# Key-page lists loaded later, gathers in flight, masks on VectorE, and small moves between engines

**Profile.** How to read it: one execution, slowest core, us unless ns; L and a number is a source line. 1 busy time by engine, 2 the same in 40 slices (tenths; PEclk the granted TensorE clock), 3 DMA queues, 4 the chain that set the end, 5 groups by cost and what they waited for, 6 DMA issues and landing times.

```text
span 2062.0 us, 35942 instructions
## 1 busy us (share of the span) xinstructions
PE 1971.8 (96%) x12214; PEld 1677.1 (81%) x12221; DVE 1560.4 (76%) x3384; ACT 1315.9 (64%) x3796; POOL 942.1 (46%) x926
## 2 busy tenths in 40 slices
PE   4999999999999999979999999999999999999987
PEld 3777767888888887868888888888888888888774
DVE  3777765576667655658888888888888888888997
ACT  2676674445545544547777777776777777777785
POOL 1400003555566565665444454444554544444552
PEclk8999999999999999999999999999999999999999
DMA  6311101233323333312112121121211211212000
GB/s 205 125 53 47 52 1 72 79 117 112 128 97 104 118 96 80 117 43 84 33 42 74 31 83 32 33 82 32 83 33 33 83 31 34 85 32 82 24 29 36
DMA packets 91158, 142.21 MB, mean 69 GB/s; under 512 B 24914, under 2 KB 63058, under 8 KB 86498
## 3 DMA queue, kind: packets, MB, share of 16 engines
q1 hardware_dynamic: 69474, 89.55, 13.0%
q0 software_dynamic: 21504, 50.37, 8.3%
HBM read 119.93 MB, written 19.93 MB: 68 GB/s over the span
## 4 chain that ended last, share of the span: by engine, by line
PE 76%; DVE 6%; POOL 5%; ACT 4%; DMA 4%; issue 4%; SPq 2%; ACTq 0%; DVEq 0%; POOLq 0%
PE PS L1721 9%; PE PS L1633 8%; PE PS L1733 8%; PE PS L1706 6%; PE PS L1688 6%; PE PS L1556 6%; PE PS L1499 6%; PE PS L1647 4%; PE PS L1691 3%; PE PS L344 3%; PE PS L1512 3%; POOL ffn_weights L1308 2%; PE PS L1527 2%; DMA ffn_weights<-in_kcache,arena 2%; PE PS L1542 2%
## 5 line engine op out<-in xcount | busy, mean ns | idle before, releaser
L1308 POOL DMA_INDIRECT ffn_weights<-in_kcache,arena x256 | 258.1, 1008 | 183.8 <-DVE ffn_weights L2047 72.7
L2593 POOL DMA_INDIRECT vcache<-in_vcache,rows x256 | 248.5, 971 | 83.1 <-issue 64.7
L2599 POOL TENSOR_TENSOR vcached_lo<-vcache,vcached_hi 128x512 fp32r<-128x512 f32 x64 | 83.2, 1300 | 392.4 <-ACT vcached_hi L2430 392.4
L2448 ACT ACTIVATE pr<-pr,sm 128x640 f32<-128x640 f32 x256 | 209.5, 821 | 66.2 <-DVE sm L2063 66.2
L2079 DVE TENSOR_TENSOR prT_lo<-PS,prT_hi 128x512 fp32r<-128x512 f32 x320 | 208.1, 682 | 30.2 <-ACT prT_hi L2459 30.2
L2459 ACT ACTIVATE prT_hi<-PS 128x512 fp32r<-128x512 f32 x320 | 178.0, 597 | 72.7 <-PE PS L1706 72.6
L2063 DVE CUSTOM_DVE_ANT_0 pr<-PS,ffn_weights,sm 128x640 f32<-128x640 f32 x256 | 210.8, 879 | 1.7 <-PE PS L1691 1.7
L1706 PE MATMUL PS<-consts,pr 128*128 128x128 f32 x1280 | 173.1, 273 | 4.7 <-DVE prT_lo L2079 3.7
L1706 PEld LDWEIGHTS PS<-consts,pr 128*128 128x128 f32 x1280 | 149.9, 141 | 29.5 <-DVE prT_lo L2079 5.3
L1688 PE MATMUL PS<-kT_hi,qT_hi 128*128 128x320 f32 x512 | 156.0, 313 | 7.3 <-DVE sm L2063 6.5
L1688 PE MATMUL PS<-kT_lo,qT_hi 128*128 128x320 f32 x512 | 154.4, 309 | 0.0
(11 more groups left out here) (323 smaller groups left out, 6374.9 us busy)
## 6 DMA issues: line engine op xcount, KB each, us to landing
arena<-in_wqkv SPq DMA_DIRECT2D x16, 1536.0 KB, 6.7
arena<-in_wo SPq DMA_DIRECT2D x16, 1024.0 KB, 6.8
turned_keys<-ffn_weights POOLq DMA_DIRECT2D x64, 256.0 KB
kcache<-turned_keys SPq DMA_DIRECT2D x256, 64.0 KB, 1.9
arena<-in_wcT SPq DMA_DIRECT2D x8, 1024.0 KB, 6.5
ffn_weights<-in_kcache,arena POOLq DMA_INDIRECT x256, 2.6
vcache<-in_vcache,rows POOLq DMA_INDIRECT x256, 2.5
arena<-in_xT SPq DMA_DIRECT2D x8, 256.0 KB, 7.8
```

Source lines behind the costliest of these rows:

```text
L1308: pool.indirect_dma_start(out=key_pages[:, n % 2, c, :], out_offset=None, in_=T["kcache"], in_offset=bass.IndirectOffsetOnAxis(ap=key_rows ...
L2448: act.activation(pr2[:, h, :], pr2[:, h, :], ACT.Exp, bias=nm2[:, h:h + 1], scale=-1.0, accum_out=rs2[:, h:h + 1]).then_inc(a2_ex, 1)
L2593: pool.indirect_dma_start(out=vcache[:, c, :], out_offset=None, in_=T["vcache"], in_offset=bass.IndirectOffsetOnAxis(ap=rows[:, g, b, c:c ...
```

**Timings so far.**

| stage, us of the span | TensorE | VectorE | ScalarE | GpSimd | clock |
|---|---|---|---|---|---|
| 0 to 45, start | 15.45 | 17.40 | 9.00 | 3.18 | 0.81 |
| 45 to 270, first layer | 219.34 | 161.67 | 154.73 | 32.78 | 0.99 |
| 401 to 621, attention 1 | 220.00 | 153.09 | 112.30 | 129.77 | 1.00 |
| 954 to 1280, attention 2 | 325.67 | 275.30 | 238.63 | 161.09 | 1.00 |
| 1897 to 2062, last group and end | 140.85 | 144.49 | 113.91 | 78.30 | 0.97 |
| whole span | 1971.8 | 1560.4 | 1315.9 | 942.1 | 0.988 |

**Task.**

```python
def _L1_cond2_ref(x, Wq, Wk, Wv, Wo, q_norm_w, k_norm_w, k_cache, v_cache, block_table, cache_seqlens):
    q = (x @ Wq.T).reshape(bsz, seqlen, 32, 128)
    k = (x @ Wk.T).reshape(bsz, seqlen, 8, 128)
    v = (x @ Wv.T).reshape(bsz, seqlen, 8, 128)
    q, k = _rope(_rmsnorm(q, q_norm_w), pos), _rope(_rmsnorm(k, k_norm_w), pos)
    kc = k_cache[block_table].reshape(bsz, 512, 8, 128)      # 16 pages of 32 tokens
    vc = v_cache[block_table].reshape(bsz, 512, 8, 128)
    k_all, v_all = concatenate([kc, k], 1), concatenate([vc, v], 1)
    valid = concatenate([arange(512)[None, :] < cache_seqlens[:, None], ones], 1)
    scores = where(valid, einsum(q, k_all) * SCALE, -1e30)   # each key head serves 4 query heads
    return einsum(softmax(scores), v_all).reshape(bsz, seqlen, 4096) @ Wo.T
```

**Patch.** The four loads of the key-page lists leave the start and are issued after the first table of attention 1; VectorE makes row numbers of them before item 4. A gather of key pages no longer waits for the gather before it to land, and the two buffers have a semaphore each. The masks go from GpSimd to VectorE: two after item 63 of attention 1, one in each of the first six items of attention 2. Attention 2 takes its output weights one item later than its other weights, loads each item's keys when that item is stored, GpSimd takes the norm factors between the two halves of a value gather, and one of five pieces of weights to split. In the last six items VectorE takes the low part of the previous output after the four row maxima.

```diff
+        NLOADF, NSETUP = 6, 10
+        NROWS = 3
         SPLIT = (0, 0), (0, 1), (1, 0)
...
                 sp.dma_start(page_i[q * 32:(q + 1) * 32, :], T["pages"][q, :].partition_broadcast(32)).then_inc(s_setup, 16)
-            for q in range(4):
-                sp.dma_start(key_page_i[q * 32:(q + 1) * 32, :],
-                             T["pages"].rearrange("c (b q) -> q (c b)", q=CHUNKS)[q, :].partition_broadcast(32),
-                             allow_slow_non_contiguous=True).then_inc(s_setup, 16)
             sp.dma_start(clen_i[:], T["cache_len"].partition_broadcast(P)).then_inc(s_setup, 16)
             sp.dma_start(small_i[:, 0:B], T["ids2"].partition_broadcast(P)).then_inc(s_setup, 16)
...
                               ALU.mult, ALU.add).then_inc(s_setup, 1)
-            dve.tensor_scalar(key_row0[:], key_page_i[:], float(PAGE * G), cst["inpage"],
...
             if not FIRST_TURN <= i <= LAST_TURN:
                 return range(0)
             first = i - FIRST_TURN + (i - FIRST_TURN + B - 1) // B
-            return range(first, min(first + 1 + (i % B == FIRST_TURN), ITEMS))
+            return range(first, min(first + 1 + (i % B == FIRST_TURN % B), ITEMS))
 
         def pool_turned_keys(pool):
             def gather(n):
                 g, b = group_of(n)
                 wait(pool, s_kpt, n - 1)
-                wait(pool, s_kpg, 16 * CHUNKS * n)
                 for c in range(CHUNKS):
                     pool.indirect_dma_start(out=key_pages[:, n % 2, c, :], out_offset=None, in_=T["kcache"],
                                             in_offset=bass.IndirectOffsetOnAxis(ap=key_rows[:, g, c, b:b + 1], axis=0)
-                                            ).then_inc(s_kpg, 16)
+                                            ).then_inc(s_kpg[n % 2], 16)
 
             def store(n):
                 pool.wait_ge(s_kpt, n + 1)
...
             pool.wait_ge(s_x2, B)
+            pool.wait_ge(s_setup, 16 * (NSETUP + 4) + NROWS + 1)
...
-
-        def pool_masks(pool):
-
-            pool.wait_ge(s_kps, 16 * ITEMS)
-            for b in range(B):
-                pool.tensor_scalar(keymask[:, b, 0:CACHED], cst["iota"], clen[:, b:b + 1], -NEG,
-                                   ALU.is_ge, ALU.mult).then_inc(a2_mask, 1)
-                pool.memset(keymask[:, b, CACHED:NKEY], 0.0).then_inc(a2_mask, 1)
 
...
             table(0)
+            sp.wait_ge(s_setup, 16 * NSETUP + NROWS)
+            for q in range(4):
+                sp.dma_start(key_page_i[q * 32:(q + 1) * 32, :],
+                             T["pages"].rearrange("c (b q) -> q (c b)", q=CHUNKS)[q, :].partition_broadcast(32),
+                             allow_slow_non_contiguous=True).then_inc(s_setup, 16)
             sp.wait_ge(s_ymm, B)
...
                 wait(sp, a2_wl, QPARTS * g)
                 sp.dma_start(stage_qkv.rearrange("p t n -> p (t n)"),
                              T["wqkv2"][g, :, :, :].rearrange("p t n -> p (t n)")).then_inc(a2_w, 16)
+
+            def load_out_weights2(g):
                 wait(sp, a2_wol, GH * g)
                 sp.dma_start(stage_out.rearrange("p h n -> p (h n)"),
                              T["wo2"][g, :, :, :].rearrange("p h n -> p (h n)")).then_inc(a2_wo, 16)
 
             def load_keys(n):
                 wait(sp, a2_kcl, n)
+                if n < ITEMS - 1:
+                    sp.wait_ge(s_kps, 16 * (n + 1))
                 for r in range(4):
                     sp.dma_start(kcache[32 * r:32 * (r + 1), :, :],
                                  turned_kept[n, r, :, :].rearrange("(a j) n -> j a n", j=32)).then_inc(a2_kg, 16)
 
             load_weights2(0)
-            sp.wait_ge(s_kps, 16 * ITEMS)
+            load_out_weights2(0)
             sp.wait_ge(s_wst, 16 * UNITS_Q)
             for n in range(ITEMS):
...
                     turn_keys(n)
+                if i == ITEMS - 1:
+                    own_masks()
+                    mask(0)
+                    mask(1)
 
...
 
+            def key_rows0():
+                dve.wait_ge(s_setup, 16 * (NSETUP + 4) + NROWS)
+                dve.tensor_scalar(key_row0[:], key_page_i[:], float(PAGE * G), cst["inpage"],
+                                  ALU.mult, ALU.add).then_inc(s_setup, 1)
+
             def turn_keys(n):
-                dve.wait_ge(s_kpg, 16 * CHUNKS * (n + 1))
+                dve.wait_ge(s_kpg[n % 2], 16 * CHUNKS * (n // 2 + 1))
                 wait(dve, s_kps, 16 * (n - 1))
...
 
+            masked = {}
+
+            def own_masks():
+                dve.wait_ge(s_kps, 16 * ITEMS)
+                dve.wait_ge(s_kpt, ITEMS)
+                ch.mark(dve.memset(keymask[:, :, CACHED:NKEY], 0.0))
+
+            def mask(b):
+                masked[b] = ch.mark(dve.tensor_scalar(keymask[:, b, 0:CACHED], cst["iota"], clen[:, b:b + 1], -NEG,
+                                                      ALU.is_ge, ALU.mult))
+
             def row_max(i, h):
                 b = i % B
+                if i < B and h == 0:
+                    dve.wait_ge(ch.sem, masked[b])
                 dve.wait_ge(a2_sc, 4 * i + h + 1)
                 dve.tensor_tensor_reduce(
                     pr2[:, h, :].rearrange("p (a n) -> p a n", a=2), PS[:, SCORE_BANK[h]:SCORE_BANK[h] + 2, 0:HALF],
...
                     hidden_steps(q - 2, 0)
-                if i:
+                if i and q < 2:
                     lo_of_o(i - 1)
                 for h in range(GH):
                     row_max(i, h)
+                if q >= 2:
+                    lo_of_o(i - 1)
                 reciprocals(i, (0, 1))
...
                 if new_weights:
+                    dve.wait_ge(a2_wl, QPARTS * (g + 1) + 3)
...
                 if b == B - 3 and g < G - 1:
-                    for part in range(3):
+                    for part in range(2):
                         lo_of_weights(g + 1, part)
+                if i + 2 < B:
+                    mask(i + 2)
                 if q >= 1:
                     centre(q - 1)
...
             dve_layer0(dve, lo_of_gated, lo_of_weights1, lo_of_v1, softmax_max1, normalise1, lo_of_probs1, lo_of_o1, add1)
+            key_rows0()
             for i in range(GH, ITEMS):
                 step1(i)
             dve.wait_ge(s_rope, 1)
-            dve.wait_ge(a2_mask, 2 * B)
...
                     hi_of_weights(0, KT)
-                    hi_of_cached_k(0)
                 if i == ITEMS - 1:
                     hi_of_own_v(0)
+                    hi_of_cached_k(0)
                     hi_of_q(0)
...
 
+            def lo_of_weights(g, t):
+                pool.wait_ge(a2_wl, QPARTS * g + t)
+                pool.wait_ge(a2_wh, QPARTS * g + t + 1)
+                pool.tensor_tensor(w_qkv[1][:, t, 0:GH * HD], stage_qkv[:, t, 0:GH * HD], w_qkv[0][:, t, 0:GH * HD],
+                                   ALU.subtract).then_inc(a2_wl, 1)
...
 
-            lo_of_cached_k(0)
             pool.wait_ge(a1_sc, ITEMS)
             load_values(0, (0, 1))
             factors(0)
+            lo_of_cached_k(0)
             load_values(0, (2, 3))
             for i in range(ITEMS):
                 lo_of_cached_v(i)
                 if i + 1 < ITEMS:
-                    load_values(i + 1)
+                    load_values(i + 1, (0, 1))
                     factors(i + 1)
+                    load_values(i + 1, (2, 3))
                     lo_of_cached_k(i + 1)
+                if i % B == B - 3 and i // B < G - 1:
+                    lo_of_weights(i // B + 1, 2)
...
             pool_turned_keys(pool)
...
```

More of the change, by code:

```diff
@@ L280, in build @@
         s_ym, s_g8 = sem("token_means"), sem("gate_ready")
-        NLOADF, NSETUP = 6, 14
+        NLOADF, NSETUP = 6, 10
+        NROWS = 3
         SPLIT = (0, 0), (0, 1), (1, 0)
@@ L1184, in dve_positions @@
             dve.tensor_scalar(row0[:].rearrange("p b c -> p (b c)"), page_i[:], float(PAGE * G), cst["inpage"],
-                              ALU.mult, ALU.add).then_inc(s_setup, 1)
-            dve.tensor_scalar(key_row0[:], key_page_i[:], float(PAGE * G), cst["inpage"],
                               ALU.mult, ALU.add).then_inc(s_setup, 1)
@@ L1208, in pool_tables @@
             ch.link(pool.memset(halves[:, 16:24], EPS_LN))
-            pool.wait_ge(s_setup, 16 * NSETUP + 4)
+            pool.wait_ge(s_setup, 16 * NSETUP + NROWS)
             pool.wait_ge(s_const, 16 * 3)
@@ L1269, in build @@
         a2_xT, a2_xh, a2_xl = sem("a2_x_transposed"), sem("a2_x_hi"), sem("a2_x_lo")
-        a2_kg, a2_vg, a2_mask = sem("a2_cached_k_loaded"), sem("a2_cached_v_loaded"), sem("a2_key_masks")
+        a2_kg, a2_vg = sem("a2_cached_k_loaded"), sem("a2_cached_v_loaded")
         a2_q, a2_kv = sem("a2_q"), sem("a2_kv")
-        s_kpg, s_kpt, s_kps = sem("key_pages_gathered"), sem("key_pages_turned"), sem("turned_keys_stored")
+        s_kpg = [sem(f"key_pages_gathered{n}") for n in range(2)]
+        s_kpt, s_kps = sem("key_pages_turned"), sem("turned_keys_stored")
```

(4 more changed lines are left out.)

**Forecast.** The prediction took TensorE, busy 96% of the span, to bound the kernel. Its terms, 12 + 13 + 5 + 2 = 32 us, gave about 2038 us, range 2026 to 2054 us.

**Effect.** Change in run time: -2.4%.

The changed kernel took 2021.62 us (median of 4 runs, 2018.66 to 2024.16), the kernel before 2070.85 us beside it: a ratio of 0.9762 with a 95% interval of 0.9745 to 0.978, 49.2 us less. The kernels of this document were timed in three batches, in which the kernel before took 2070.9, 2086.6 and 2084.1 us. The second and third batch ran on two different chips; the chip of the first is not on record. So times are compared within a batch, and across batches the stretches of the traces. The changed kernel itself was timed in the first and third batch only.

A forecast was written before the change was run, and what follows sets the result against it.

The forecast's parts named there:

- The bound: Whole kernel: TensorE is busy 96% of the span, so only its idle or lower-clock stretches can be won.
- The start: Start of the kernel: key-page lists moved behind let the second adapter's load start up to 13.3 us earlier; 12 us counted.
- The hand-over to attention 2: Between the attentions: masks leave GpSimd for VectorE, TensorE's 13.2 us idle and lower clock shrink; 13 us counted.
- Gathers in flight: Attention 1, 133 us from 667 us: gathers no longer wait for each other's landing, TensorE idles 4.8 us; 5 us counted.
- The last group's order: Last six items: VectorE no longer delays the row maxima by a 691 ns subtraction; at most 4.1 us, 2 counted.
- Norm factors between gathers: Attention 2, GpSimd: moving the norm factors lies off the path; 0 us.
- The way to a slower time: Seven group changes: VectorE waits 5 us each for GpSimd's weights, 35 us in all, ending at 2073 us; slower 0.04.

**Why the gain was larger than forecast.**

The change gained 49.2 us where 32 were forecast, and 58.7 us in another batch of runs, in which the kernel before took 2084.1 us instead of 2070.9. In that other batch three moves made 55 of the 58.7 us, each by taking away waits of TensorE: late lists 19.2 us at the start, masks on VectorE 15.0 us at the hand-over (both from traces), and norm factors between the gathers 20.8 us (that move run by itself), which the forecast had put at nothing. In the batch of the forecast the two traces show 17.0 us at the start, 6.5 in attention 1, 14.5 at the hand-over and 5.5 in attention 2, which is 5.0, 1.5, 1.5 and 3.5 us over the forecast; 5.7 of the 49.2 us stand in neither trace.

- **The bound.** Said: TensorE bounds the kernel, and only its idle and slow stretches can be won. This held for the stretches that were named, but the list was too short: it left out attention 2, where TensorE was busy for 325.67 of 326 us in one stretch of the first trace and seemed to have nothing to give.
- **The start, 12 us forecast, 17.0 us in the traces.** The place was right and the size was off. The forecast counted the lists' issue, 13.3 us, and took off something because other loads share the DMA engines. But a load of 4 KB behind the lists took 4.63 us to issue, and 0.42 us without them, so the second adapter's load moved by 17.9 us; the forecast left out the small load's 4.2 us, and nothing was to be taken off. With the lists alone put back, that load was issued at 35.55 us again and attention 1 began 18.5 to 21.3 us later. The Trainium skill's page "DMA: Bandwidth & Descriptors", section "Rules for kernel authors", says that a DMA whose last dimension isn't contiguous becomes one descriptor for each element. The trace agrees: the first 60 us hold 5263 packets under 512 B with the lists and 1106 without, and the lists have 4 x 32 x 32 = 4096 elements.
- **The hand-over to attention 2, 13 us forecast, 14.5 us in the traces.** Right in mechanism and nearly in size. With the masks alone put back on GpSimd the time from the last transposition of key pages to the first output product of attention 2 was 55.4 us instead of 39.5.
- **Gathers in flight, 5 us forecast.** The forecast said that VectorE waited for gathered key pages where TensorE stood idle for 4.8 us. This was a misreading: of VectorE's waits there, 12.2 us ended with the landing of a stored page, which took 12.0 us once, and 1.1 us with a gather. The first two traces differ by 6.5 us in attention 1, near the forecast, but that is largely luck: two traces of the changed kernel differ by 7.0 us there. With the landing wait alone put back VectorE waited 26.1 us instead of 14.3 for its pages, and the stretch took 583.9 us, within the 573.6 to 585.1 of the kernels without the wait. The traces of kernels with that wait average 582.2 us there and those without 579.8, so 2.4 us. An estimate from two timed runs of one batch (2032.63 us with the wait back, 2042.67 with the masks back less their 15.9) gives up to 6. The term is not separated from the scatter.
- **The last group's order, 2 us forecast, 0.1 us measured.** With the old order of VectorE's work put back in the last six items the kernel took 2025.61 us against 2025.48. TensorE's wait for the row maxima turned into one for the low part of the output.
- **Norm factors between gathers, 0 us forecast. This is the step that failed.** The forecast put them off the path, with no row to show it. Moved alone in the kernel before, the norm factors gained 20.8 us; put back behind the gathers in the changed kernel, they cost 18.8 us. The traces show two costs. The larger one stood in a busy time: VectorE's scaling of the new key, 128x128, took 0.8 us in the median of the first trace and 1.0 us in a later one. It began during GpSimd's 1.28 us subtraction of the cached keys and ended with it, item after item. The moved factors put that subtraction later, and the scaling took 0.4 us. In the first trace of before the extra time was hidden. In the second trace of the kernel before, and in the changed kernel with the factors put back, it lay on TensorE's path, and an item took about 17.0 us instead of 16.72: 10 to 12 us over 54 items. The smaller cost is two pauses of GpSimd, 3.4 us each, ahead of the factors, the only places in the first trace where VectorE waited for them in attention 2: 4.2 us in the first trace, 5.8 and 7.3 us in the two others, nothing with the factors between the gathers. In the batch of the forecast the move was not run by itself; its traces show only the pauses' 4.2 us of it.
- **The way to a slower time.** Said: VectorE's wait for GpSimd's piece of the weights could cost 5 us at each of seven group changes. In the traces of the changed kernel a group change has two items of 17.1 to 17.2 us instead of one, against 16.72 otherwise: about 0.4 us more, 3 us in all. The kernel before with the factors moved alone has the same two items, so it isn't the piece of weights that costs it.

That GpSimd's subtraction holds the scaling is read from the traces; no run took the subtraction itself away. The traces hold both cases: a scaling that met no subtraction took 0.27 to 0.45 us, in the kernel before as in the changed one. The Trainium skill's page "SBUF — State Buffer", section "Who interferes with whom", says that GpSimd and a VectorE instruction in a two-port mode, which a tensor_scalar can enter when its operands allow it, exclude each other for the whole of an instruction, the first to start going first. The traces agree: in the two traces of before, 126 of 128 such scalings began during GpSimd's subtraction, and all of these ended 0.08 to 0.09 us after it, however early or late they had begun. That this scaling ran in such a mode is not shown by any run.

Two things stay open. Why the kernel before runs at 16.72 us per item in its first profile and at about 17.0 in its second, in another batch, wasn't found; the two rhythms differ in when ScalarE delivers the high part of the cached keys (GpSimd waits 0.30 us for it in one, 0.73 in the other), which may be cause or consequence. And 5.7 of the 49.2 us aren't in the two traces of the forecast's batch; the slower rhythm in part of the timed runs of the kernel before would explain them, but those have no trace, so this is not shown.

**What to carry to other kernels.**

Look for an instruction that is much longer than its size asks for, and see whether its end falls on the end of an instruction of another engine in every repetition; such a lockstep cost nothing in one trace here and 10 to 12 us in others, so "off the path" in one trace is no zero. Loads that issue slowly also slow the issue of the loads behind them: count to the moment when the waiting load is issued, not the slow loads' own time. A single pair of traces can differ by several us from chance in a stretch that waits for gathers, so a term read from one stall deserves a wide margin.

**What the runs showed of the hardware.**

- Four DMAs of 4 KB, element by element, held SyncE's queue for 13.77 us and made the next one's issue 4.63 us instead of 0.42. Issued from 159.8 us on, in the kernel after, they delayed nothing: the first layer keeps its step of 31.35 us there.
- A mask of 128x512 (a comparison and a product by one instruction) took GpSimd 2.00 us and VectorE 0.29 to 0.34 us.
- The kernel before took 2070.9, 2086.6 and 2084.1 us in three batches, the changed one 2021.6 and 2025.5 in the first and third. The two traces of the kernel before differ by 19.0 us, 15.9 of them in attention 2, where most items took 17.0 us instead of 16.72; with the norm factors moved alone, on the chip of the third batch, an item took 16.72 us again.
- On VectorE a scaling of 128x128 that began 0.04 to 1.08 us into GpSimd's subtraction of 128x512 ended 0.08 to 0.09 us after it in 126 of 126 cases, and the profile shows VectorE as busy, not waiting, all that time; without the overlap it took 0.27 to 0.45 us.
- GpSimd paused for 3.4 us between two value gathers once or twice in each of ten traces; with the norm factors behind the gathers each cost 2.1 to 3.7 us of an item, and with the factors between the gathers the steps show nothing of it.
